# Three of six attention weights split and projected before the first half; the other three beside the first two halves

## The diff under test

There are six staging places instead of two: the two old ones, `pe_again`, `blocks` and two (`w_extra`) in the part of `matrices` that later holds the turned edges (`edge_t_hi`, `edge_t_lo`). Weight halves 0 to 5 (`n2e_q`, `n2e_k`, `n2e_v`) are loaded without a wait and split in the setup. Halves 6 and 7 (`e2n_q`) are split at the ends of the first half's two quads. Halves 8 to 11 (`e2n_k`, `e2n_v`), with their scaling and bias products, stand in the second quad of the second half. Of the edges' side of batch 0, the two groups of the queries move into the first quad of the second half; the other six stay behind it (their turns would overwrite `w_extra`), and their first instructions on TensorE and ScalarE wait for the biases.

```diff
 SIDE_SPLITS = [([2], [3], [4]), ([5], [6, 7], [])]
+SECOND_PIECES = [([(2, 0), (2, 1), (3, 0)], [(3, 1)], []), ([], [], [])]
+SECOND_SPLITS = [([2], [3], []), ([], [], [])]
+FIRST_EDGES_PIECES = [(j, c) for j in (0, 1, 4, 5, 6, 7) for c in range(2)]
+FIRST_EDGES_SPLITS = [0, 1, 4, 5, 6, 7]
 END_PIECES = [([(2, 0), (2, 1), (3, 0)], [(3, 1)], []), ([], [(0, 0), (0, 1), (1, 0), (1, 1)], [])]
...
 SETUP_ORDER = [("w", 0), ("w", 1), ("g", 0), ("g", 1), ("w", 2), ("w", 3), ("g", 2), ("w", 4), ("g", 3), ("w", 5),
-               ("g", 4), ("w", 6), ("g", 5), ("w", 7), ("g", 6), ("w", 8), ("g", 7), ("w", 9), ("w", 10), ("w", 11)]
+               ("g", 4), ("g", 5), ("g", 6), ("g", 7)]
+SETUP_WEIGHTS = 6
+WEIGHTS_AT_QUADS = {0: 6, 1: 7}
+WEIGHTS_MID, WEIGHTS_END = (8, 9), (10, 11)
+W_PLACES = 6
 COLUMN_VECTORS = ["n2e_q_b", "n2e_k_b", "e2n_q_b", "e2n_k_b", "norm1_g", "norm1_b"]
...
         self.turned = 2 * min(self.index, 4) if self.by_pe else 2 * (self.index - 4)
-        self.late = self.index == 2 * B - 1
+        self.late = self.index in (2, 2 * B - 1)
     def projection(self, j):
...
             pe_t_lo.append(place(DC, N))
+        w_extra = [nc.alloc_sbuf_tensor_at(f"w_extra{i}", [P, CH, D], F32, offset=feed.base + 4 * (taken[0] + i * CH * D))
+                   for i in range(2)]
         edge_t_hi, edge_t_lo = place(DC, N), place(DC, N)
...
         HALVES = 2 * len(WEIGHTS)
-        CH = DC // 2
         stage = [rows[a][:, :, :].rearrange("p (c a) n -> p c (a n)", c=CH) for a in (1, 2)]
+        stage += [pe_again[:, :, :], blocks[:, :, :].rearrange("p (c a) n -> p c (a n)", c=CH)]
+        stage += [w_extra[i][:, :, :] for i in range(2)]
+        b_across = turned[:, :, :].rearrange("p c n -> p (c n)")
+        def w_place(n):
+            return (n, 1) if n < W_PLACES else (2 + (n - W_PLACES) % 4, 2 + (n - W_PLACES) // 4)
         def v_parts(slot, t, lo):
...
             do_half(start)
-            do_half(Half(1, 1, 1, 1, before=start, ahead=False))
-            do_project(Side(2, 0, 0))
+            second = Half(1, 1, 1, 1, before=start, side=Side(2, 0, 0), ahead=False)
+            do_half(second)
+            do_project(second.side)
             for k in range(B - 2):
...
                         .then_inc(feed.staged[at], 16)
+            def load_weights(*halves):
+                for n in halves:
+                    at = w_place(n)[0]
+                    if n >= W_PLACES:
+                        sp.wait_ge(s_w_lo, n - 4 + 1)
+                        hold(sp, s_passed["sp"])
+                    src = w[WEIGHTS[n // 2]].rearrange("(c p) o -> p c o", p=P)
+                    sp.dma_start(stage[at], src[:, CH * (n % 2):CH * (n % 2) + CH, :]).then_inc(s_stage[at], 16)
             def setup():
                 load_x(0, 0)
+                load_weights(0, 1, 2)
                 for n in COLUMN_VECTORS:
                     sp.dma_start(col[n][:, :], columns[n]).then_inc(s_columns, 16)
-                for n in range(HALVES):
-                    if n >= 2:
-                        sp.wait_ge(s_w_hi, n - 1)
-                        hold(sp, s_passed["sp"])
-                        sp.wait_ge(s_w_lo, n - 1)
-                        hold(sp, s_passed["sp"])
-                    src = w[WEIGHTS[n // 2]].rearrange("(c p) o -> p c o", p=P)
-                    sp.dma_start(stage[n % 2], src[:, CH * (n % 2):CH * (n % 2) + CH, :]).then_inc(s_stage[n % 2], 16)
-                    if n == 5:
-                        sp.wait_ge(s_x, 16)
-                        load_x(1, 1)
-                        load_adj(1, 0)
-                        for a, src in ((1, bv1_row), (2, bv2_row)):
-                            sp.dma_start(bv_row[a][:, :], src.to_broadcast([P, D])).then_inc(s_bv, 16)
+                load_weights(3, 4, 5)
+                sp.wait_ge(s_x, 16)
+                load_x(1, 1)
+                load_adj(1, 0)
+                for a, src in ((1, bv1_row), (2, bv2_row)):
+                    sp.dma_start(bv_row[a][:, :], src.to_broadcast([P, D])).then_inc(s_bv, 16)
                 for dst, src in zip((late.gain2_c, late.bias2_c, late.b1_c), ff_columns):
                     sp.dma_start(dst[:, :], src).then_inc(s_ff_columns, 16)
+                load_weights(6, 7)
                 sp.wait_ge(s_mask, 1)
...
                 store_pe(0, 0)
+                load_weights(8, 9)
                 store_pe(1, 1)
...
                     load_adj(2, 0)
+                    load_weights(10, 11)
                 elif h.is_second:
...
                     pool.wait_ge(s_max, h.head0 + 1)
+                if h.is_first:
+                    pool.wait_ge(s_bv, 32)
+                if h.att == 2 and h.batch == 0:
+                    pool.wait_ge(s_biases, 2)
                 src = pe_again if h.att == 2 else pe[h.par]
...
                     last.then_inc(s_pv, 1)
-            def bias_product(n):
-                pe_eng.wait_ge(s_stage[n % 2], 16 * (n // 2 + 1))
-                raw = stage[n % 2]
-                if n < HALVES - 2:
+            def bias_product(side, n):
+                at, loads = w_place(n)
+                pe_eng.wait_ge(s_stage[at], 16 * loads)
+                raw = stage[at]
+                if n in WEIGHTS_MID:
                     pe_eng.wait_ge(s_columns, 16 * len(COLUMN_VECTORS))
+                    pe_eng.wait_ge(s_lo, side.first + 3)
                     for o in range(DC):
...
                             d = CH * (n % 2) + c
-                            last = mm(quad_ps[n % 2][:, o:o + 1], raw[:, c, o * P:(o + 1) * P],
+                            last = mm(proj_ps[0][:, (n % 2) * DC + o:(n % 2) * DC + o + 1], raw[:, c, o * P:(o + 1) * P],
                                       col["norm1_b"][:, d:d + 1], start=c == 0, stop=c == CH - 1)
...
                     pe_eng.wait_ge(s_b_bcast, 1)
+                    pe_eng.wait_ge(s_lo, side.first + 4)
                     for c in range(CH):
                         d = CH * (n % 2) + c
-                        last = mm(heads_ps[0][:, :], probs[:, 0, :, :].rearrange("p t n -> p (t n)")[:, d * P:(d + 1) * P],
-                                  raw[:, c, :], start=d == 0, stop=d == DC - 1)
+                        last = mm(proj_ps[1][:, :], b_across[:, d * P:(d + 1) * P], raw[:, c, :],
+                                  start=d == 0, stop=d == DC - 1)
                 last.then_inc(s_w_bias, 1)
...
                         side_piece(side, n, 1)
-                    elif n >= HALVES - 4:
-                        bias_product(n)
-                pe_eng.wait_ge(s_w_hi, HALVES)
-                pe_eng.wait_ge(s_w_lo, HALVES)
-                pe_eng.wait_ge(s_biases, 2)
             def project(side):
-                for j, c in BETWEEN_PIECES if side.late else [(j, c) for j in range(GROUPS) for c in range(2)]:
+                if side.batch == 0:
+                    pe_eng.wait_ge(s_biases, 2)
+                for j, c in FIRST_EDGES_PIECES if side.batch == 0 else BETWEEN_PIECES:
+                    if side.batch == 0 and c == 0 and j in (4, 6):
+                        pe_eng.wait_ge(s_w_hi, {4: 10, 6: 12}[j])
+                        pe_eng.wait_ge(s_w_lo, {4: 10, 6: 12}[j])
                     side_piece(side, j, c)
...
                             side_piece(h.side, j, c)
+                    if h.is_second and q == 0:
+                        pe_eng.wait_ge(s_w_hi, 8)
+                        pe_eng.wait_ge(s_w_lo, 8)
                     side_pieces(h, q, 0)
+                    if h.is_second and q == 1:
+                        for n in WEIGHTS_MID:
+                            bias_product(h.side, n)
                     for u in range(q * QUAD, (q + 1) * QUAD):
...
                     side_pieces(h, q, 1)
+                    if h.is_second and q == 1:
+                        for n in WEIGHTS_END:
+                            bias_product(h.side, n)
                     weigh_values(h, 2 * q)
...
                 name = WEIGHTS[n // 2]
+                at, loads = w_place(n)
                 if n < HALVES - 4:
-                    act.wait_ge(s_stage[n % 2], 16 * (n // 2 + 1))
+                    act.wait_ge(s_stage[at], 16 * loads)
                 else:
                     act.wait_ge(s_w_scaled, n - (HALVES - 4) + 1)
-                act.activation(w_hi[name][:, CH * (n % 2):CH * (n % 2) + CH, :], stage[n % 2], ACT.Copy)\
+                act.activation(w_hi[name][:, CH * (n % 2):CH * (n % 2) + CH, :], stage[at], ACT.Copy)\
                     .then_inc(s_w_hi, 1)
             def setup():
-                act.wait_ge(s_columns, 16 * len(COLUMN_VECTORS))
                 for what, n in SETUP_ORDER:
...
                             x_relu(0, 0)
-                        elif n == 7:
+                        elif n == 5:
                             x_relu(1, 1)
                     else:
+                        if n == 2:
+                            act.wait_ge(s_columns, 16 * len(COLUMN_VECTORS))
```

(69 more changed lines are left out.)

## What the kernel has to compute

```python
h = relu(layernorm(x))                       # called pe from here on
eq, nk, nv = lin(pe, n2e_q), lin(pe, n2e_k), lin(pe, n2e_v)
edge = ln(attn(eq, nk, nv, mask=adj.T) + pe, norm1_g, norm1_b)
nq, ek, ev = lin(pe, e2n_q), lin(edge, e2n_k), lin(edge, e2n_v)
node = ln(pe + attn(nq, ek, ev, mask=adj), norm2_g, norm2_b)
out = x + ln(node + lin(gelu(lin(node, ffn_1)), ffn_2), norm3_g, norm3_b)
```

## Baseline

| | |
|---|---|
| time, median of 3 runs | 3350.12 us (3349.99 to 3352.5) |
| profiled execution, own time | 3349.4 us |
| its span | 3347.6 us |
| PE / PEld busy | 3276.9 us (98%) / 2919.7 us (87%) |
| DVE / ACT / POOL busy | 2269.5 / 1503.6 / 1493.1 us |
| PE, first three of 40 slices (83.7 us each) | 6, 8, 9 tenths busy |
| granted clock in them | 8, 9, 9 tenths |

### Its profile

How to read it: one execution, slowest core, us unless ns; L and a number is a source line. 1 busy time by engine, 2 the same in 40 slices (tenths; PEclk the granted TensorE clock), 3 DMA queues, 4 the chain that set the end, 5 groups by cost and what they waited for, 6 DMA issues and landing times. The chain is left out here.

```text
span 3347.6 us, 61433 instructions
## 1 busy us (share of the span) xinstructions
PE 3276.9 (98%) x21584; PEld 2919.7 (87%) x21584; DVE 2269.5 (68%) x5749; ACT 1503.6 (45%) x4136; POOL 1493.1 (45%) x1133
## 2 busy tenths in 40 slices
PE   6899999999999999999999899999999999999997
PEld 5799999999999999999999778888888888888886
DVE  5688888888888888888888854444444444444443
ACT  4566666666666666666666631111111111111110
POOL 1255555555565555555554443333333333333334
PEclk8999999999999999999999999999999999999999
DMA  3122322323233323223232252111111111111110
GB/s 117 45 74 74 74 74 74 74 71 83 70 74 78 75 70 76 73 72 77 70 81 72 55 155 62 51 51 50 50 50 50 43 34 43 44 47 43 47 51 26
DMA packets 521789, 217.49 MB, mean 65 GB/s; under 512 B 385472, under 2 KB 465344, under 8 KB 521536
## 3 DMA queue, kind: packets, MB, share of 16 engines
q1 hardware_dynamic: 521536, 214.24, 24.4%
HBM read 148.14 MB, written 66.06 MB: 64 GB/s over the span
## 5 line engine op out<-in xcount | busy, mean ns | idle before, releaser
L796 PE MATMUL proj_ps<-matrices 128*128 128x256 f32 (+1 forms) x2560 | 805.2, 315 | 4.5 <-DVE matrices L1088 3.0
L798 PE MATMUL proj_ps<-matrices 128*128 128x256 f32 (+1 forms) x2560 | 780.5, 305 | 0.0
L797 PE MATMUL proj_ps<-matrices 128*128 128x256 f32 (+1 forms) x2560 | 779.8, 305 | 0.0
L1523 ACT ACTIVATE hid<-hid_ps,b_c 128x512 f32<-128x512 f32 x256 | 176.6, 690 | 1155.5 <-PE hid_ps L1466 1155.5
L1559 DVE CAST hid_hi<-hid 128x512 fp32r<-128x512 f32 x256 | 156.7, 612 | 711.4 <-ACT hid L1523 711.4
L796 PEld LDWEIGHTS proj_ps<-matrices 128*128 128x128 f32 x2560 | 488.5, 191 | 38.3 <-issue 5.8
L798 PEld LDWEIGHTS proj_ps<-matrices 128*128 128x128 f32 x2560 | 488.4, 191 | 22.1
L990 ACT ACTIVATE probs<-quad_ps,neg_max 128x256 f32<-128x256 f32 x1024 | 468.8, 484 | 77.9 <-DVE neg_max L1114 68.8
L797 PEld LDWEIGHTS proj_ps<-matrices 128*128 128x128 f32 x2560 | 489.2, 191 | 16.3
L1114 DVE CUSTOM_DVE_ANT_0 quad_ps<-quad_ps,mask 128x256 f32<-128x256 f32 x1024 | 402.2, 458 | 13.0 <-POOL mask L708 8.7
L1464 PE MATMUL hid_ps<-z_t_hi,matrices 128*128 128x512 f32 x1024 | 399.1, 390 | 5.0 <-PEq L394 4.4
(11 more groups left out here) (114 smaller groups left out, 6702.8 us busy)
## 6 DMA issues: line engine op xcount, KB each, us to landing
pe<-x SPq DMA_DIRECT2D x32, 512.0 KB, 3.7
pe_rows<-pe SPq DMA_DIRECT2D x32, 512.0 KB, 2.8
pe_again<-pe_rows SPq DMA_DIRECT2D x32, 512.0 KB, 3.7
node_rows<-rows SPq DMA_DIRECT2D x64, 256.0 KB, 2.9
z_blocks<-node_rows SPq DMA_DIRECT2D x64, 256.0 KB, 4.3
z<-node_rows SPq DMA_DIRECT2D x16, 1024.0 KB, 6.8
xr<-x SPq DMA_DIRECT2D x16, 1024.0 KB, 8.0
out<-xr SPq DMA_DIRECT2D x64, 256.0 KB, 2.0
```

The lines of the kernel that those rows point to most:

```text
L796: mm(out, stat_hi, mov_hi, start=first, stop=False)
L797: mm(out, stat_hi, mov_lo, start=False, stop=False)
L798: return mm(out, stat_lo, mov_hi, start=False, stop=last)
```

## Measured

Run time stayed within half a per cent, down by 0.46%.

The changed kernel takes 3334.98 us (median of 5 runs, 3334.47 to 3335.79) against 3351.29 us before in the same measurement (5 runs, 3349.99 to 3352.5): a ratio of 0.9954 [0.9943, 0.9964], 16.3 us faster. The profiled execution took 3334.47 us, its span is 3332.7 us, 14.9 us less than before.

The account below looks back on a forecast made before the run. Until the first scores a serial setup, not TensorE's sums, was taken as the bound. Terms -27 + 4 + 15 - 2 + 1 - 2 = -11 us gave 3339 us, range 3329 to 3348; faster by over 0.2% with 0.74.

Parts of the forecast that it names:

- Setup, -27 forecast: Before the first scores: six weight halves stay, all loaded at once; scores at about 34 us instead of 61.08, 27 us gained.
- the 14 us that the forecast used: Setup: the time from which the forecast counted TensorE's products up to the first scores.
- a little more: Setup: allowance on top of 18.4 us of products, for the low clock and normalising the second batch's rows.
- count of 144 products: Setup: TensorE needs six groups of 24 products before the scores; at 78 in 9.94 us, 18.4 us.
- Second half, +4 forecast: Second half: takes 48 products and bias products, about 12 us of TensorE, partly into idle time; about 4 us longer.
- Wait behind the second half, +15 forecast: Behind the last probabilities: VectorE's four halves, sum of heads and biases take about 15 us, TensorE nearly without work.
- Projection, -2 forecast: Edges' projection: loses 6 us of products but starts at a low clock; 2 us gained.
- First half, -1 forecast: First half: two splits cost about 1 us, the clock gives about 2 us back.
- TensorE half idle: Setup, while the last six weight halves pass: TensorE half idle and granted 0.67 of its clock.
- The forecast of a slower kernel: Splits delay maxima and scores, second half grows 12 us, projection wholly at low clock: near 3357 us; slower had chance 0.09.

## Afterwards

### Why the prediction was right, and where its sum was off

The main cause of the gain: the splits of the last six weight halves, with their loads through two places, no longer stand between the projections of batch 0 and the first scores. These start at 36.5 us instead of 61.1, which gains 24.6 us; 12.0 us of it come back as one wait behind the second half, where TensorE waits for the same work on VectorE. 14.1 us are left where the third half begins, and the median fell by 16.3 us, from 3351.3 to 3335.0. With the six halves moved and the loads of the first six left as they were, the kernel took 3337.7 us, most of the gain. The prediction named this removal and this return, and said 11 us (3339 us).

The move is not the only way to that gain. With six places and the early loads, nothing moved, the kernel took 3339.0 us. Both remove the same thing, VectorE's waits for loads and for the bias products behind them: the last four halves and the biases take 21.4 us in the kernel before, 14.9 with six places, and 14.9 behind the second half.

What the move adds to the places stays open. Where the third half begins, the changed kernel is 4.7 us ahead of the run with six places: 15.3 us out of the setup and 1.3 from the first half, 3.7 from a shorter projection, less 3.7 in a longer second half and 12.0 of the wait. But 5.5 of the 15.3 us are a later start of the projections (17.3 us against 11.8): that run still made ScalarE and VectorE wait at the start for the small vectors, a wait that the changed kernel had moved. If all that follows came 5.5 us earlier, six places without the move would begin the third half near 121.4 us, against 122.2 in the changed kernel. That is an estimate from these rows; no run has the places with the wait moved.

Term by term:

- **Setup, -27 forecast, -24.6 measured.** Mis-sized at both ends. The projections began at 11.8 us, 2.8 us earlier than before and 2.2 us ahead of the 14 us that the forecast used. The moved wait gives 1.25 us of that: ScalarE's table load (1.28 us) runs at 0.7 us, not at 7.9 us when the first weights have landed, and with the old order of the loads and the two places put back the projections began at 13.35 us. The early loads give the other 1.55 us. But the projections took 24.7 us instead of the 20 in the sum. The first 25 products ran at the low clock, one every 0.21 us instead of 0.12. ScalarE normalises batch 1 ahead of the copies of the next projection group, in the program's order, and TensorE stood still for 3.4 us; then the granted clock fell to 0.50 for about 3 us. With that normalisation behind those copies the first scores came at 32.7 us and the kernel took 3331.7 us. The forecast allowed for all this only as "a little more". Its count of 144 products did no harm: the trace has 120, of which 24 have 512 columns and not 256.
- **Second half, +4 forecast, +3.7 measured.** The idle time there took up most of the 12 us: TensorE was busy for 26.7 us instead of 15.8. The two groups of queries cost this stretch only 0.6 us: put back behind the half they make the kernel 5.6 us slower. Without the queries it is still 3.1 us longer than in the kernel before: 1.2 us in the first quad, where VectorE starts the maxima 2.3 us after the first scores instead of 1.1, behind a weight split, and 1.9 us in the second, which has the bias products.
- **Wait behind the second half, +15 forecast, +12.0 measured.** The chain's length was read right (91.8 to 106.7 us is 14.9 us), but the whole of it was counted as idle. TensorE still had the last bias product and products with the values to do until 94.7 us, 3 us into the chain.
- **Projection, -2 forecast, -3.7 measured.** It was 5.8 us shorter by its products (48 at 0.12 us); the low clock after the wait took only about 2 us back (granted 0.50 until about 112 us), not 4.
- **First half, -1 forecast (1 us of splits, 2 us of clock), -1.4 measured.** The clock is 1.00 all through, against 0.92: the first quad is 1.8 us shorter. The second, which stands behind a split, is 0.4 us longer.

That the total is nearer than its terms is in part luck: the setup's gain was put 2.4 us too high, the other terms together cost 5.4 us less than forecast, and the two partly cancel. One reading was loose too: the forecast called TensorE half idle while the last halves passed, and named the stretch from 40 to 50 us for it, in which TensorE was busy for 8.9 of the 10 us. From 31.7 us to the first scores it was busy for 16.8 of 29.4.

The forecast of a slower kernel needed a second half 12 us longer and a projection wholly at the low clock (with 8 and 12 us on top of 3339 it should have read 3359 us, not 3357). Neither came. The splits do stand right ahead of the maxima (in the first half VectorE starts them at 55.66 us, behind a split that ends at 55.64), but TensorE has side work in that time, and the first half did not grow.

The granted clock bears out what the Trainium skill says in "TensorE: Matmul & The Clock Gate", section "What's actually happening", that it has two levels and follows how busy TensorE has been. It was 1.00 when the wait of 12 us began, 0.50 from 100 us on, and 1.00 again from 113 us, with work resumed at 106.7 us.

### What to carry to other kernels

Work taken out of a serial start is not gone: find the next instruction that needs its result, and count as gain only what other engines' work covers until there. Two remedies that remove the same wait (more buffers, or moving the work) don't add up, so measure each alone, and give each run the small changes that go with it: here one moved wait, by the estimate above, weighs as much as the difference that it was meant to show. And in an engine that runs in program order, look for an instruction of a later batch that stands ahead of a copy which TensorE waits for: here that order alone cost 3.3 us.

### What the runs showed of the hardware that was not expected

The granted clock fell although the records of the products show TensorE busy without a gap. In the changed kernel's second half, 32 products of one column (3.73 us, each with a 128x128 float32 weight load) run from 81.46 us, and 16 transposes follow them. Two groups of TensorE's timeline there:

```profile
81.46 3.73 PE L944 MATMUL proj_ps<-norm_b_col,w_extra 128*128 128x1 f32 x32
85.20 3.77 PE L911 MATMUL quad_ps<-ident,probs 128*128 128x128 f32 x16
```

The windows of that stretch (length, TensorE's busy time, granted clock, DMA share, GB/s):

```profile
84.00:85.00 1.00, 1.00 (x11) 1.00 0.00 0
85.00:86.00 1.00, 1.00 (x6) 0.67 0.00 0
86.00:87.00 1.00, 1.00 (x5) 0.50 0.00 0
```

In the kernel before, TensorE stood still at the same place for 3.65 us, waiting for the exponentials, and its clock fell there too:

```profile
109.00:110.00 1.00, 0.66 (x5) 1.00 0.00 0
110.00:111.00 1.00, 0.89 (x5) 0.68 0.00 0
111.00:112.00 1.00, 1.00 (x5) 0.50 0.00 0
```

So the low clock, which both kernels have there, explains no part of the second half's 3.7 us. Nor do the 3.77 us of the transposes (1.91 in the first half) measure it: the weight loads of each four start 0.91 us apart, behind ScalarE's exponentials of one head. The clock fell at this place in all three runs that keep the products of one column there. No run takes them away, so what made it fall stays open. The Trainium skill's "TensorE: Matmul & The Clock Gate", section "HAM oscillation — how this bites in real kernels", speaks of idle gaps as the way in which the clock falls back; here the records of the products show no gap ahead of the fall.
